# Graph layers of a GNN and mixture kernel: the destination strips of 4, 4, 4, 4, 3, 3, 3 tiles become 2, 4, 4, 4, 4, 4, 3

**Profile.** The page is one execution under the profiler, slowest core; times in us unless marked ns, Lnnn a source line. Parts: engine busy times, 40 slices in busy tenths (PEclk is TensorE's granted clock), DMA queues, the critical chain, the costliest instruction groups (busy, mean ns, idle before and its releaser), DMA issues.

```text
span 2437.0 us, 31818 instructions
## 1 busy us (share of the span) xinstructions
PE 2215.7 (91%) x10936; PEld 1627.4 (67%) x10983; DVE 1128.4 (46%) x3023; ACT 615.8 (25%) x1125; POOL 812.3 (33%) x984
## 2 busy tenths in 40 slices
PE   4247999999999999999999999599999999996997
PEld 3113444465455456777777778489999999995776
DVE  6986778800000010433333333477676676752122
ACT  0055656521120001323232333201111121202221
POOL 1287888711113000000000000376666666650200
PEclk9998999999999999999999999799999999997999
DMA  4001221133113322000000011243333333311000
GB/s 109 0 1 55 69 94 42 51 105 123 55 40 107 108 81 70 1 11 2 11 1 11 1 32 41 71 110 97 89 96 93 97 93 97 92 47 36 11 22 21
DMA packets 110241, 139.85 MB, mean 57 GB/s; under 512 B 16113, under 2 KB 95930, under 8 KB 109962
## 3 DMA queue, kind: packets, MB, share of 16 engines
q1 hardware_dynamic: 86842, 79.72, 10.5%
q0 software_dynamic: 19968, 57.96, 8.8%
q10 hardware_dynamic: 3280, 0.21, 0.1%
HBM read 110.69 MB, written 27.16 MB: 57 GB/s over the span
## 4 chain that ended last, share of the span: by engine, by line
PE 81%; DVE 7%; issue 4%; POOL 3%; ACT 2%; DVEq 2%; DMA 2%; SPq 0%; PEld 0%; POOLq 0%; PEldq 0%
PE ps L662 21%; PE ps L860 14%; PE ps L877 10%; PE ps L795 7%; PE ps L812 7%; PE ps L835 6%; PE ps L976 4%; PE ps L962 3%; PE ps L684 3%; PE ps L641 1%; DVE hbs L1380 1%; POOL hau L500 1%; DVEq L1389 1%; DVE slot L1380 1%; PE ps L773 1%
## 5 line engine op out<-in xcount | busy, mean ns | idle before, releaser
L558 POOL DMA_INDIRECT hau<-node_table,idx_src x416 | 396.1, 952 | 987.5 <-issue 869.1
L860 PE MATMUL ps<-hbs,hau 128*128 128x256 f32 x1600 | 406.4, 380 | 0.0
L877 PE MATMUL ps<-hau 128*128 128x192 f32 x1664 | 338.2, 329 | 22.4 <-issue 15.7
L877 PEld LDWEIGHTS ps<-hau 128*128 128x128 f32 x1664 | 291.9, 191 | 47.0 <-issue 17.3
L860 PEld LDWEIGHTS ps<-hbs,hau 128*128 128x128 f32 x1600 | 294.4, 190 | 22.4
L1575 DVE TENSOR_TENSOR hau<-ps,hau 128x384 f32 x416 | 231.1, 556 | 166.0 <-PE ps L877 154.1
L662 PE MATMUL ps<-slot,hau 128*128 128x512 bf16 (+2 forms) x1179 | 245.0, 352 | 3.9 <-DVE slot L1380 2.9
L1530 DVE SCALAR_TENSOR_TENSOR hbs<-ps,rout,hbs 128x256 f32<-128x256 f32 x200 | 89.0, 481 | 324.0 <-PE ps L795 324.0
L1131 ACT ACTIVATE slot<-ps,bn_t,bn_s 128x640 f32<-128x640 f32 x160 | 141.1, 884 | 271.1 <-PE ps L812 152.8
L1097 ACT ACTIVATE hau<-zero_bf 128x4096 f32<-128x4096 bf16 x25 | 90.2, 3615 | 462.7 <-PE ps L860 462.7
L500 POOL TENSOR_SCALAR hau<-iota_w,hau 128x128 bf16<-128x128 f32 x236 | 174.0, 744 | 83.5 <-PE ps L643 50.1
(11 more groups left out here) (264 smaller groups left out, 2697.0 us busy)
## 6 DMA issues: line engine op xcount, KB each, us to landing
slot<-counts SPq DMA_DIRECT2D x4, 3200.0 KB, 12.5
hbs<-counts SPq DMA_DIRECT2D x3, 3200.0 KB, 12.6
hau<-node_table,idx_src POOLq DMA_INDIRECT x416, 2.8
counts<-slot SPq DMA_DIRECT2D x2, 3200.0 KB, 11.7
counts<-hbs SPq DMA_DIRECT2D x2, 3200.0 KB, 11.7
hbs<-in_x SPq DMA_DIRECT2D x2, 3072.0 KB
counts<-slot SPq DMA_DIRECT2D x2, 2400.0 KB, 9.2
hbs<-counts SPq DMA_DIRECT2D x2, 2400.0 KB, 10.5
```

Source lines behind the costliest of these rows:

```text
L558: g.indirect_dma_start(out=ring[:, q % SLOTS, t % 4, :], out_offset=None, in_=node_table[:, :], in_offset=bass.IndirectOffsetOnAxis(ap=idx ...
L860: mm = pe.matmul(ps[:, 4 + tile % 2, 0:D], sums[:, h * RELS + r, p0:p0 + P], rw[h][:, r, :], start=(i == 0), stop=(i == HALVES * RELS - 1))
L877: mm = pe.matmul(ps[:, t % 4, h * MW:(h + 1) * MW], ring[:, q % SLOTS, t % 4, h * P:(h + 1) * P], spots[:, t % MBUF, :], start=True, stop= ...
```

**Timings so far.**

| What | Value |
|---|---|
| median of 3 runs | 2438.71 us (2438.15 to 2441.76) |
| profiled execution, its own time | 2438.68 us |
| its span | 2437.0 us |
| granted TensorE clock, mean | 0.977 |
| PE busy | 2215.7 us (91%) |
| DVE, ACT, POOL busy | 1128.4, 615.8, 812.3 us |
| chain that ended last | PE 81%, DVE 7%, issue 4%, POOL 3% |
| stretch 306 to 360 us (turn 2) | PE 51.61, DVE 44.33, POOL 44.75 us busy |
| stretch 360 to 407 us (turn 3) | PE 45.88, DVE 36.39, POOL 41.46 us busy |
| stretch 493 to 516 us (turn 6) | PE 23.00, DVE 1.91, POOL 3.89 us busy |

**Task.**

```python
def _gcn_layer(x, src, dst, norm, W, b, n_nodes):
    h = x @ W
    msg = h[src] * norm[:, None]
    out = jax.ops.segment_sum(msg, dst, num_segments=n_nodes)
    return out + b
x = _gcn_layer(x_piece, src, dst, norm, W1, b1, n_nodes)
x = jax.nn.gelu(x)
x = _gcn_layer(x, src, dst, norm, W2, b2, n_nodes)
x = jax.nn.gelu(x)
x = _gcn_layer(x, src, dst, norm, W3, b3, n_nodes)
```

**Modification.** The list of tiles per strip changes. The number of quads per strip follows from it: 18, 19, 19, 19, 15, 16, 12 (118 in all) become 10, 20, 20, 20, 20, 20, 12 (122), because a quad that reaches over the border of two strips is handled in both. Since 20 quads have to fit behind 25 source tiles, the first quad now stands behind tile 5 and no longer behind tile 6. The order in which layer 2 takes its source tiles is written in terms of the list; its last ones are still those of the strip made last. The columns of a layer stay 3126 in all.

```diff
-CT = [4, 4, 4, 4, 3, 3, 3]
+CT = [2, 4, 4, 4, 4, 4, 3]
...
-TAKEN = [MADE[0], MADE[1], MADE[2][TILES - 3 - 16:TILES - 3] + MADE[2][:6] + MADE[2][TILES - 3:]]
+TAKEN = [MADE[0], MADE[1], MADE[2][CT[5] + CT[6]:TILES - CT[4]] + MADE[2][:CT[5] + CT[6]] + MADE[2][TILES - CT[4]:]]
...
-                    if 6 <= i < 6 + quads:
-                        dense_tile(n, i, True, lambda: pair(n + 1, i - 6, 0))
-                        pair(n + 1, i - 6, 1)
+                    if 5 <= i < 5 + quads:
+                        dense_tile(n, i, True, lambda: pair(n + 1, i - 5, 0))
+                        pair(n + 1, i - 5, 1)
```

**Predicted.** POOL was to pace the work ahead of turn 0, DVE turn 0, PE layers 1 and 2. Turns 1 to 5 add 21.5 us, turn 0 ends 11.5 earlier: 10 slower, 2449 us, range 2439 to 2458.

**Effect.** About level: a run takes 0.27% more time than it did.

The changed kernel took 2445.61 us, median of 10 runs (2443.32 to 2448.73), beside 2438.9 us for the kernel before in the same rounds: ratio 1.0027, 95% interval 1.0019 to 1.0035. It is 6.7 us slower.

The account below looks back on a forecast made before the run.

Parts of the forecast that it names:

- Layers 1 and 2 unchanged: Layers 1 and 2: bound by PE and keeping their columns, so nothing was expected to change there.
- Turn 0 ends 11.5 us earlier: Layer 0, turn 0: starts 13.6 us earlier (8 quads at 1.70 us), one quad more costs 2.1 us.
- I take the cadence to be DVE's: Turn 0: DVE sets about 2.1 us per quad, so narrowing the strip to 256 columns does not shorten it.
- Turns 1 to 4 at 54 us each: Layer 0: 3.4 us weight products, 5 source tiles at 1.3, 20 quads at 2.2; 216 us together.
- Turn 5 at 45.5 us: Layer 0: 3.4 us weight products, 13 plain tiles at 1.3 (now 512 wide), 12 quads at 2.1.
- Turn 6 at no change: Layer 0, turn 6: the forecast gave it no term; its net counts only turn 0 and turns 1 to 5.
- 2.2 us per quad in turns 1 to 4: Layer 0: price of each of the 20 quads in the forecast's sum for these turns.
- the strongest way to the other side: Start-of-turn stall does not grow: turns 1 to 4 at most 50.5 us, about 2434 us; faster by over 0.2%: 9%.
- Added columns land in turns where both count: Layer 0: columns leave turn 0, hidden behind DVE; added quads and columns both cost in later turns, 21.5 us more.

**Why the prediction was right, and which terms were off.**

The change made the kernel 6.7 us slower (2445.61 against 2438.9 us); the prediction said 10 us slower, with 2449 us and a range of 2439 to 2458.

In this part a quad is two pairs, each with two products on PE and one addition on DVE; the pace is the time from one pair to the next, and a plain tile is a source tile without a pair.

**The main cause of the measured outcome.** The five strips of 4 tiles need 20 quads of edges each. They are made in turns 0 to 4, which made 19, 19, 19, 15 and 16 quads before, and 25 source tiles leave no room behind the twentieth. It costs by itself and by where it ends: with one quad fewer in each of these five turns, and so one plain tile behind the last, the changed kernel took 2434.94 us, 10.7 less, which is more than the whole loss, and layer 0 ended 10.2 us earlier. In that run four of the quads left out are the change's own (118 quads became 122), and the fifth was there before, in another strip. By the traces 6.3 of the 10.2 us are waits of PE for DVE's last additions at the five changes of turns (7.64 us in all with the twentieth quad, 1.35 without); the rest is the quads' own time, less that of the plain tiles. Part of this was to be had in the kernel before as well: with its strips unchanged and only the first pair one tile earlier, layer 0 ended 4.1 and 2.8 us earlier in two traces, and the kernel took 2436.88 us, 1.8 less, which is hardly clear of noise. Against that, the gain expected of a narrow first strip was only half there. The work ahead of turn 0 did get 13.1 us shorter. But the 16 us of PE work that left turn 0 (150 matmuls, 256 columns fewer; an estimate from 0.219 us per 512-column matmul) gave only 1.4 us, in the first three steps. Behind them DVE's two instructions per pair set a pace of 1.02 us at 256 columns, where it had been 1.01 at 512: with DVE's work for these pairs halved the changed kernel's turn 0 took 30.5 us in place of 40.55, and the kernel 2437.61 us. The same halving in the kernel before left its turn 0 as it was (39.5 against 39.9 us).

**Layers 1 and 2 unchanged: right.** The end of layer 0 moved by 6.6 us and the end of layer 2 by 6.9.

**Turn 0 ends 11.5 us earlier: right, and 0.9 short.** 8 quads fewer ahead, at 1.70 us each, were to give 13.6 us and gave 13.1. One quad more was to cost 2.1 and the turn took only 0.6 longer from its first pair, so it ended 12.4 earlier. Two pairs at 1.03 us were added, and the slow ones at the start got quicker: before, the first three steps took 1.89, 1.95 and 1.41 us, and after, the first three took 1.26, 1.30 and 1.26. Those were the steps at the lower clock: PE had waited 12.0 and 25.8 us, the granted clock was 0.50 in the 2 us from 208 us before and from 195 us after, and a product of 500 columns took 0.57 to 0.62 us, against 0.38 at the full clock. PE stood nowhere idle in these steps, so it was the limit there, and the narrow strip did shorten them. The prediction had no term for these 1.4 us; that the 0.5 us missing ahead of the turn took part of them back is luck.

**"I take the cadence to be DVE's": half right.** It is true of the narrow turn 0. In the 512-column turn of before, from which it was read, PE needs the same 1.0 us per pair, and with DVE's work halved nothing happened. A DVE busy for 37.99 of 41 us doesn't show that it alone is the limit when PE is busy for 39.83.

**Turns 1 to 4 at 54 us each: right for three, 3.0 off for turn 1.** Turns 2, 3 and 4 took 54.0 us. Turn 1, cut as the prediction did (from weight products to weight products), took 51.0: its weight products are those of the 2-tile strip, 1.73 us in place of 3.45, and only two tiles have to be split by POOL and ACT during its pairs, so that its pace is 1.035 and not 1.067 us per pair. This is the term that was mis-sized, and most of the 3.4 us between the forecast and the measured time: the prediction gave turn 1 the price of a turn that follows a wide strip.

**Turn 5 at 45.5 us: 0.9 off.** It took 44.6, cut in the same way. The sum of turns 1 to 5 was 257.5 and not 261.5, which is 17.6 more than before and not 21.5. Cut at its end, turn 5 took 7.5 us longer than before with the same 12 quads: 4.0 of it went when turns 4 and 5 were kept at 384 columns, 1.4 is the wait at its start, and 0.9 the weight products of one tile more (3.62 against 2.75 us).

**Turn 6 at no change: 0.9 off.** It took 23.24 in place of 22.37 us, since the weight products of strip 5 stand in it, and that strip now has 4 tiles. In all, turn 1's weight products began 11.8 us earlier, turns 1 to 5 took 17.6 us more and turn 6 took 0.9 more, which makes the 6.7 us.

**2.2 us per quad in turns 1 to 4: a mixture.** The trace shows three parts: a pair every 1.01 to 1.03 us, steps of 1.3 us while POOL splits tiles, and about 1.4 us once per turn at the change. The sum came out right since the kernel before has that wait ahead of turns 1 to 3, too, and the number was taken from turn 1. That is luck in part: by the same prices turn 3 of before, with 15 quads and 10 plain tiles, would come to 49.4 us, and it took 47.5. Such a stall was named as the strongest way to the other side (it does not grow, turns of 50.5 us, 2434 us). It did not grow, and it did not go away either, because the first pair moved up by one tile and the pairs grew by one quad: the end of the turn stayed full. With 19 quads the same start gave turns of 51.9 to 52.2 us.

**"Added columns land in turns where both count": a third of them.** With turns 4 and 5 kept at 384 columns the kernel took 2441.2 us, 4.4 less than with 512, of 16 us of PE work taken away. The mean pace of the pairs did not fall with the width (1.079 us at 384 columns, 1.066 at 512): only the tiles without a pair show it.

What stays open: how the gains of halving DVE's work in turn 0 (8.0 us) and of leaving out the twentieth quads (10.7 us) would add up; it wasn't run. In the changed kernel the place of the twentieth quad was not varied without its work, either: the 6.3 us of waits are read from two traces.

**What to carry to other kernels.**

Before work is moved between stages, find for each stage the engine that sets its pace, and be sure by halving that engine's work: a narrower tile in a stage that another engine paces saves next to nothing, and two engines can be at their limit at once. A schedule that puts side work behind each step of the main loop should leave the last step free when the next loop waits for that side work: here a plain tile behind the last pair, got by starting the pairs one tile earlier in the kernel before, was worth 1.0 to 1.4 us per turn. When a size is a divisor with borders, count what the borders repeat (118 quads became 122) and whether the loop still has slots for it.

**What the runs showed of the hardware that was not expected.**

DVE's comparison for the key columns took 0.46 us or 0.90 us, by what POOL did at the time. The timeline of the changed kernel in turn 2 (L505 is one of POOL's two steps that split a tile, L500 its source columns):

```profile
300.91 0.67 POOL L505 TENSOR_TENSOR hau<-hau,hbs 128x256 f32<-128x256 f32 x1 [0.96 <-ACT hbs L1055]
...
301.01 0.90 DVE L1370 TENSOR_TENSOR hau<-hau 128x600 bf16<-128x600 f16 x1
...
301.56 1.70 POOL L500 TENSOR_SCALAR hau<-iota_w,hau 128x128 bf16<-128x128 f32 x2
...
302.42 0.46 DVE L1370 TENSOR_TENSOR hau<-hau 128x600 bf16<-128x600 f16 x1
...
302.80 0.67 DVE L1380 TENSOR_TENSOR hbs<-ps,hbs 128x500 f32 x1
```

And at the end of turn 1, while POOL was setting the buffer to zero:

```profile
282.46 7.07 POOL L492 MEMSET hbs<- 128x2760 bf16 x3
...
284.08 0.46 DVE L1370 TENSOR_TENSOR hau<-hau 128x600 bf16<-128x600 f16 x1
```

The slow one, from 301.01 to 301.91, began while POOL's splitting ran and met the first of its columns. It is the splitting that goes with the long comparison: behind turn 0, 35 of the 37 comparisons that lay over a splitting took more than 0.80 us, and none of the 147 others more than 0.61. Beside the columns alone it was POOL that got slower: the two instructions of the row at 301.56 took 0.82 and 0.90 us, against 0.60 elsewhere, with the comparison of 0.46 us inside the second. The addition, which takes one of its inputs from PSUM, kept its 0.67 us, and beside the memset the comparison kept its 0.46. Most steps of 1.3 us in turns 1 to 5 stand where the comparison was slow. The Trainium skill (SBUF — State Buffer, the section "SBUF: two separate sides") says that DVE and GpSimd share one pair of ports, held for a whole instruction, and that a DVE operation with two SBUF inputs competes for it only with a GpSimd operation that reads SBUF. By that rule the comparison, with two such inputs, and POOL's columns or splitting should hold each other up, while the memset and the addition should hold up nobody; the rows agree, with the comparison longer beside the splitting and the columns longer beside the comparison. No run here took the overlap away, so its share of a turn was not measured by itself.
